# Extra TensorE products around the last attention tile and the two global maxima of a transformer kernel

### What does this kernel compute?

```python
def _act_fake_quant(x, clip_factor):
    scale = jax.nn.sigmoid(clip_factor) * jnp.max(jnp.abs(x)) / QMAX
    return jnp.clip(_ste_round(x / scale), -QMAX - 1.0, QMAX) * scale
...
x = x + _L1_xattn_ref(_layernorm(x), ctx_1024, ctx_1024, mask, Wq, Wk, Wv, Wo)
...
xq = _act_fake_quant(x, clip_x[0])
gate = jnp.einsum('bsh,ih->bsi', xq, _weight_fake_quant(w_gate))
up = jnp.einsum('bsh,ih->bsi', xq, _weight_fake_quant(w_up))
h = _act_fake_quant(jax.nn.silu(gate) * up, clip_down[0])
return jnp.einsum('bsi,hi->bsh', h, _weight_fake_quant(w_down))
```

### What does the change do?

A helper issues products of the bf16 identity with 512 columns of the gate weights into bank 1, which nobody reads. It is called at five places: 14 products ahead of the last tile's output products, 16 ahead of and 7 behind the product that shares the maximum of x, 17 ahead of and 8 behind the one that shares the maximum of the hidden values. At the step before the last tile TensorE waits for the gate weights and for the last reader of bank 1; ahead of the 17 it waits for all SiLU results.

```diff
--- before.py
+++ after.py
@@ -65,6 +65,7 @@
     MR = 32
     W_PARTS = 3
     WARM = 16
+    WARM_LAST_TILE, WARM_X_MAX, WARM_X_INTEGERS, WARM_H_MAX, WARM_H_INTEGERS = 14, 16, 7, 17, 8
     BQ = 2
     LAST_BY_POOL, LAST_BY_VECTOR = (1, 2, 4), (0, 3, 5)
 
@@ -1744,8 +1745,17 @@
             pe.wait_ge(n1["fold_low"], 2 * LAST_G)
             pe.wait_ge(n0["addmask_steps"], ADDMASK_STEPS)
 
+            def keep_warm(products):
+
+                for _ in range(products):
+                    mm(banks[1][:, :], identb[:, :], wgT[:, 0, 0:512], True, True)
+
             def step3(s):
                 n, i = n3, s - 2
+
+                if s == NT:
+                    pe.wait_ge(n0["w_transposed_0"], 16 * W_PARTS)
+                    pe.wait_ge(n["scores3_shifted"], 2 * NT - 2)
 
                 def score_bank(q):
                     return banks[3 * (s % 2) + q][:, 0:HG[q][1] * L]
@@ -1787,6 +1797,7 @@
                     for q in range(len(HG)):
                         scores(q)
                 if i == NT - 1:
+                    keep_warm(WARM_LAST_TILE)
                     wait(pe, n["x_after_attn3"], i)
                     o_ = attn3
                     for part, (j0, j1) in enumerate(LAST_CHUNKS):
@@ -1860,7 +1871,9 @@
                 pe.wait_ge(steps, 2)
                 mm(banks[7][:, 0:P], ones[:, :], spread[:, :], True, True).then_inc(spread_sem, 1)
 
+            keep_warm(WARM_X_MAX)
             share_max(n["xmax_spread"], n["xmax_steps"])
+            keep_warm(WARM_X_INTEGERS)
             for k in range(2):
                 pe.wait_ge(n0[f"w_transposed_{k}"], 16 * W_PARTS)
             for e in range(2):
@@ -1868,7 +1881,10 @@
             for g in range(NG):
                 gate_up(g)
 
+            pe.wait_ge(n["silu_ready"], NI * NG)
+            keep_warm(WARM_H_MAX)
             share_max(n["hmax_spread"], n["hmax_steps"])
+            keep_warm(WARM_H_INTEGERS)
 
             pe.wait_ge(n0["w_transposed_2"], 16 * W_PARTS)
 
```

### What does the profiler show before the change?

The page is one execution under the profiler, slowest core; times in us unless marked ns, Lnnn a source line. Parts: engine busy times, 40 slices in busy tenths (PEclk is TensorE's granted clock), DMA queues, the critical chain, the costliest instruction groups (busy, mean ns, idle before and its releaser), DMA issues. The chain is left out here.

```text
span 539.2 us, 11097 instructions
## 1 busy us (share of the span) xinstructions
PE 490.1 (91%) x3154; PEld 339.7 (63%) x3154; DVE 456.1 (85%) x1351; ACT 385.4 (71%) x1067; POOL 347.3 (64%) x460
## 2 busy tenths in 40 slices
PE   7989999999999978899998999999999866899486
PEld 6667777787788753666665666666666652334265
DVE  2559888999999968899998988899998846999876
ACT  3565555555655556889999988788899715999582
POOL 1034554555555554988888898899999832999321
PEclk9999999999999998999999999999999987999799
DMA  7930202012122155666556986666666541342297
GB/s 275 396 136 1 40 1 41 11 31 41 26 55 40 37 174 99 119 117 117 102 125 119 168 157 128 117 116 117 117 115 115 105 85 42 96 89 49 79 383 289
DMA packets 144828, 60.24 MB, mean 112 GB/s; under 512 B 136352, under 2 KB 137984, under 8 KB 143872
## 3 DMA queue, kind: packets, MB, share of 16 engines
q1 hardware_dynamic: 140736, 50.46, 42.3%
q0 software_dynamic: 3600, 8.91, 4.9%
q10 hardware_dynamic: 432, 0.18, 0.2%
HBM read 13.00 MB, written 4.19 MB: 32 GB/s over the span
## 5 line engine op out<-in xcount | busy, mean ns | idle before, releaser
L1594 PE MATMUL bank<-arena,work 128*128 128x256 f16 (+2 forms) x1536 | 215.7, 300 | 15.5 <-DMA work<-work 14.5
L1594 PEld LDWEIGHTS bank<-arena,work 128*128 128x128 f16 x1536 | 147.9, 99 | 81.2 <-issue 18.5
L1594 PE MATMUL bank<-work 128*128 128x128 f32 (+3 forms) x704 | 124.5, 324 | 3.5 <-POOL work L671 2.0
L1594 PEld LDWEIGHTS bank<-work 128*128 128x128 f32 (+1 forms) x704 | 99.0, 191 | 12.8 <-POOL work L671 3.4
L707 POOL TENSOR_TENSOR work<-work,small 128x770 f32<-128x770 f32 (+1 forms) x63 | 75.9, 1225 | 20.7 <-ACT small L982 20.3
L716 POOL TENSOR_TENSOR work<-work 128x770 f16<-128x770 f32 (+1 forms) x62 | 82.8, 1357 | 5.2 <-ACT work L977 5.0
L957 ACT ACTIVATE work<-bank,small 128x77 f32<-128x77 f32 x160 | 64.1, 413 | 1.1
L1342 DVE TENSOR_REDUCE small<-bank 128x5 f32<-128x385 f32 (+1 forms) x96 | 55.3, 576 | 9.6 <-PE bank L1594 9.6
L1183 DVE BATCH_NORM_STATS2 small<-x_sb 128x6 f32<-128x256 f32 x128 | 51.1, 417 | 4.2 <-DMA x_sb<-in_x 3.5
L977 ACT ACTIVATE work<-work 128x770 f16<-128x770 f32 (+1 forms) x64 | 46.0, 719 | 2.2 <-DVE work L1382 1.5
L699 POOL TENSOR_TENSOR x_sb<-x_sb,sdrow 128x256 f32<-128x256 f32 x32 | 23.3, 727 | 32.7 <-DVE sdrow L1245 32.7
(11 more groups left out here) (178 smaller groups left out, 882.5 us busy)
## 6 DMA issues: line engine op xcount, KB each, us to landing
work<-work POOLq DMA_DIRECT2D x15, 384.0 KB, 4.0
out_x<-x_sb SPq DMA_DIRECT2D x7, 512.0 KB, 3.8
x_sb<-in_x SPq DMA_DIRECT2D x3, 1024.0 KB, 20.0
work<-work POOLq DMA_DIRECT2D x7, 256.0 KB, 2.3
work<-work SPq DMA_TRANSPOSE x105, 3.5
xn<-xn POOLq DMA_DIRECT2D x3, 384.0 KB, 2.9
arena<-in_Wk SPq DMA_DIRECT2D x1, 1024.0 KB, 8.4
arena<-in_Wq_T SPq DMA_DIRECT2D x1, 1024.0 KB, 11.8
```

The costliest lines, as they stand in the source:

```text
L1594: return nc.tensor.matmul(o_, l, r, start=start, stop=stop)
```

### How fast was the old version?

| What | Value |
|---|---|
| time, median of 3 runs | 541.85 us (540.46 to 543.19) |
| time of the profiled execution | 541.09 us |
| its span | 539.2 us |
| busy share of the span: TensorE, VectorE, ScalarE, GpSimd | 91%, 85%, 71%, 64% |
| granted clock at 436 to 438, 449 to 455 and 503 to 509 us | 0.50 |
| granted clock at 439 to 448 and 456 to 502 us | 1.00 |
| pairs of 512-column products start at (clock 0.50) | 452.20, 453.06, 453.91 us |
| pairs of 512-column products start at (clock 1.00) | 456.64, 457.07, 457.51 us |
| last SiLU ends at | 500.59 us |

### What did the forecast say?

Behind the last scores the prediction saw a serial chain: last tiles' attention, normalisation, x's maximum, its integers. Terms 2.4 - 1.0 + 0.25 = +1.65 us on 541.85 gave 543.5, taken as 543.2 us, range 539.8 to 545.6.

### Did it help?

The kernel now needs 0.56% more time.

The changed kernel takes 544.7 us (median of 8 runs, 544.01 to 545.85) where the kernel before took 542.04 us in the runs beside it (median of 8). The ratio is 1.0056, with a 95% interval of 1.0036 to 1.0076: slower by 2 to 4 us (the two medians alone differ by 2.66 us, 0.49%). The profiled execution took 544.54 us.

A forecast was written before the change was run, and what follows sets the result against it.

The forecast's parts named there:

- the bound of 0.5%: Whole kernel's time against before: faster by over 0.5% 0.11, within 0.5% 0.70, slower by over 0.5% 0.19.
- push the chain by 2.4 us: Between tiles 30 and 31: 14 products take 3.0 us in a 0.58 us gap, so tile 31 starts 2.4 us later.
- the gain of full clock at the start of the feed-forward, -1.0 us: Transposes, first gate and up products: ScalarE and VectorE gain 1.7 us, the DMA-bound chain 0.3; counted as -1.0 us.
- took off 0.3 us: Whole kernel: sum 543.5, forecast 543.2 us; the gap ahead of the last SiLU and modelled product ends left tenths uncertain.
- +0.25: At the hidden values' maximum: the 17 end at 504.25, spread product started at 503.70, shrinks from 0.80 to 0.49: +0.25 us.
- the down products would gain nothing: Down products after the hidden values' maximum: no gain, since the next group waited for a DMA after them.
- The price of a product: Each 512-column extra product on TensorE: one starts every 0.215 us at clock 1.00, every 0.43 at 0.50.

### Why was the prediction right, and one of its terms wrong?

**The outcome.** The time measured was 544.7 us, inside the forecast range of 539.8 to 545.6; the forecast itself, 543.2, was 1.5 us short. The ratio of 1.0056 stands just beyond the bound of 0.5% that the forecast made less likely (0.19) than no change (0.70), but its interval, 1.0036 to 1.0076, takes in both sides of that bound.

**The main cause, and the prediction named it.** The kernel is slower because the 14 extra products of the last attention tiles stand in TensorE's order between tile 30 and tile 31 (the last), where the whole serial chain waits for TensorE. The prediction said that they stand behind tile 30 and not ahead of it, and so push the chain by 2.4 us. That is what happened. Tile 31 could start 0.58 us after tile 30's products; with the 14 in between, the time from tile 30's start to tile 31's rose from 5.68 to 7.96 us, by 2.28. The stretch behind it, down to the product that shares x's maximum, is 7.78 us with and without the change, so nothing of the 2.28 was hidden. The 14 alone made the kernel slower (1.0029, interval 1.0008 to 1.0051); the change without them was level with the kernel before (0.9996, 0.9970 to 1.0021). Put one step earlier, in the 3.75 us in which TensorE waits for tile 30's DMA, and with all other extra products kept, the same 14 made it faster than before (0.9966, 0.9945 to 0.9988). So it is their place in TensorE's order that costs, not that they are issued.

**The step that failed: the gain of full clock at the start of the feed-forward, -1.0 us.** The prediction took -1.0 as the middle between 0.3 us, which it gave to the chain through the second group's DMA, and the 1.7 us by which ScalarE and VectorE would be ahead. The products around x's maximum did what was foreseen with the clock: 1.00 in place of 0.50 ahead of the gate products. But they won only 0.2 us up to the first gate product (4.02 us against 4.24). TensorE then finished the first group of the feed-forward early, and the first weight load of the second group waited 2.72 us, not 0.44, for the DMA that transposes its input. That DMA chain gained nothing. Counted from the product that shares x's maximum, the transpose was issued at 7.57 us, not 8.19, but the second group started at 11.60, not 11.33: GpSimd, which also ran ahead, issued its next copy 0.60 us behind the transpose instead of 1.73, and the transpose landed later. In all four profiled kernels with these products a transpose there took 3.4 to 3.5 us from issue to landing (median of two), in the three without them 3.1. No run moved that copy alone, so that the two transfers hold each other up is likely, but not shown.

So the head start of ScalarE and VectorE was lost in that wait, and in two of the four profiled kernels the clock fell to 0.50 behind it. Counted from the product that shares x's maximum to the diagonal of the maxima of the hidden values, those two took 1.46 and 1.29 us longer than the kernel before; the two in which the clock stayed at 1.00 gained 0.46 and 0.20. None gained 1.0; in the changed kernel's own profile the term is +1.46. With these products alone the kernel was level with the one before: 1.0004 (0.9982 to 1.0026). In the changed kernel's profile the 3.6 us of longer span are 2.28 from the last tile, 1.68 from the stretch between the first gate product and that diagonal, 0.15 from the last stage, less 0.22 ahead of the gate products and 0.29 that lie ahead of tile 30 and have nothing to do with the change. How often the clock falls in the second group was not counted, so how much of the median it carries stays open. Without the term of -1.0 the prediction's sum is +2.65 us, and the two medians differ by 2.66; that they agree so closely is luck, as the interval is about 2 us wide. From its own sum, 543.5, the forecast also took off 0.3 us, the wrong way.

The Trainium skill, "TensorE: Matmul & The Clock Gate", section "HAM oscillation — how this bites in real kernels", describes a TensorE that waits for a DMA and then starts its next products slowed. The traces agree at tile 30: in the six profiled kernels in which TensorE stands idle for 3.73 to 3.77 us ahead of it, the clock is down to 0.50 within 1 us of its first product. Behind the shorter wait of the feed-forward's second group they agree in part: the clock was 0.50 behind 2.23 and 2.18 us, but stayed at 1.00 behind 1.96 and 2.20 in two other kernels.

**The small terms.** The 17 products ahead of the maximum of the hidden values did end late: the product that shares this maximum started 0.67 us after VectorE's diagonal was there, not 0.05, and was shorter by 0.42 (0.38 us, not 0.80). That makes +0.20, where +0.25 was forecast, and the products around this maximum alone measured level, 0.9997 (0.9978 to 1.0016). That the down products would gain nothing held: with those products alone, at full clock, the first twelve took 1.69 us, not 2.72, and the second group then waited 1.03 us longer for its DMA. In the changed kernel that second group even started 1.0 us later behind the first than before (4.15 us against 3.15), and still the stretch from the diagonal to the end was only 0.15 us longer.

**The price of a product was right.** 14 products from 438.33 to 441.35 us are 0.216 us each, against 0.215 in the forecast. The Trainium skill, "TensorE: Matmul & The Clock Gate", section "Wait — 56ns, not 53.3ns?", gives 215.7 ns from start to start for 512 columns at the higher clock. The trace agrees.

### What carries over to other kernels?

Filler products stand in the engine's order like any others: whatever they fill, the next real product starts behind them. So look up in the trace behind which product the pause lies, put them ahead of that wait, and size them to end before the awaited event lands (here 0.7 us before); one step later the same 14 products cost 2.3 us up to the last tile's start instead of gaining 1.7. And ask, before the clock is kept up, what ends the next wait: where a DMA does, faster products here only lengthened the wait, and sometimes the clock was lost again behind it. Ask too which other transfer a faster engine will bring forward, and what it will run beside.

### What did the runs show that was not expected?

The clock was not the same in like executions. Without the tile products, the time from tile 30 to tile 31 was 5.68, 5.53 and 5.69 us in three profiled kernels and 6.80 in a fourth, whose program is the same there; in the fourth the clock stayed at 0.50 from 434 to 440 us. In the down products the second group started 3.90 to 4.64 us after the first in the three profiled kernels that have the products around both maxima, and 3.15 or 3.16 in the other four. In those three, a packet of a DMA queue that the profile calls "instruction" moved in that stretch, and in the other four none did; whether it holds the group's data up was not tested.

Single executions of one kernel spread by up to 6 us (538.98 to 545.1 with only the 16 and 7 products around x's maximum), so that a term of 1 us is read from a trace cut at common events rather than from two spans.
